# Moving small work to the Pool engine and reordering a copy in an attention and mixture-of-experts kernel

### What does this kernel compute?

```python
x = x + attn(layernorm(x))     # y = x @ Wkqv[h] + b; k, q: 128 wide, v: 8 wide
                               # softmax(causal(q k^T / sqrt(128))) @ v, heads joined, @ Wp + bp
h = layernorm(x)
shared = (silu(h @ shared_gate.T) * (h @ shared_up.T)) @ shared_down.T
probs = sigmoid(h @ router_w.T + routing_bias)
scores, indices = top_k(probs, 2);  scores = scores / sum(scores)
g = silu(einsum('th,ehi->tei', h, gate_w)); u = einsum('th,ehi->tei', h, up_w)
combined = einsum('tei,eih,te->th', g * u, down_w, w)     # w holds the two scores
return x + shared + combined
```

### What was edited?

The Newton steps of the row normalization run on Pool instead of VectorE. The scaling of the expert weights, which ScalarE and VectorE each did within their own step, is now one Pool instruction in place; ScalarE's rounding to wh waits for it (w_scaled), and Pool makes the low half wl one slot later. The low products gul of feed-forward units 10 to 21 run on Pool. ScalarE copies oT ahead of the slot's exponentials instead of behind them, and VectorE makes xl, the low half of the normalized rows, earlier in its slot. The row additions of the first 24 tiles begin six or eight slots behind their fetch, one tile a slot, where before they stood two tiles a slot from slot 190 on.

```diff
@@ -105,19 +105,19 @@
-def rsqrt_newton(nc, link, v, y, t):
-
-    link(nc.vector.tensor_tensor(t, y, y, ALU.mult))
-    link(nc.vector.tensor_tensor(t, t, v, ALU.mult))
-    link(nc.vector.tensor_scalar(t, t, -0.5, 1.5, ALU.mult, ALU.add))
-    link(nc.vector.tensor_tensor(y, y, t, ALU.mult))
+def rsqrt_newton(eng, link, v, y, t):
+
+    link(eng.tensor_tensor(t, y, y, ALU.mult))
+    link(eng.tensor_tensor(t, t, v, ALU.mult))
+    link(eng.tensor_scalar(t, t, -0.5, 1.5, ALU.mult, ALU.add))
+    link(eng.tensor_tensor(y, y, t, ALU.mult))
...
     for _ in range(RSQRT_STEPS):
-        rsqrt_newton(nc, link, v, y, t)
+        rsqrt_newton(nc.vector, link, v, y, t)
@@ -476,6 +476,7 @@
 SORTS = 7
+SEED_LINKS = 4
 STEPS = {"rinv": 0, "on_T": 2, "proj": 4, "stats": 5, "aggr": 6, "newton0": 7, "newton1": 8, "newton2": 9, "norm": 11, "hn_T": 14, "xl": 15, "logits": 16}
@@ -533,6 +534,7 @@
 X_RING, GU_RING, LATE = 4, 4, 3
+POOL_LOW = range(10, 22)
 ORDER = ("shared", 1), ("part", 0), ("part", 1), ("part", 2), ("shared", 7)
@@ -578,7 +580,7 @@
 FETCH_AT = tuple(FFN_AT + end + LATE + 3 for end in part_ends)
-COMBINE_AT, COMBINE_EVERY = FFN_AT + part_ends[-1] - 3, 2
+COMBINE_LATE = (6, 8)
@@ -632,7 +634,7 @@
         return None
-    return COMBINE_AT + i // COMBINE_EVERY
+    return FETCH_AT[g] + (i - SPLITS[g][0]) + COMBINE_LATE[g]
...
@@ -795,6 +797,7 @@
         def _(pool):
+            newton = Chain(pool, newton_chain, 0, None)
             nc.gpsimd.memset(low[0][:, :], 0.0).then_inc(low_clear, 1)
@@ -809,6 +812,10 @@
+                if (v := t - FFN_AT - 1) in POOL_LOW:
+                    pool.wait_ge(guh_ready, v + 1)
+                    pool.wait_ge(gul_ready, v)
+                    nc.gpsimd.tensor_tensor(gul[:, v % GU_RING, 0:units[v].width], gu[:, v % 2, 0:units[v].width], guh[:, v % GU_RING, 0:units[v].width], ALU.subtract).then_inc(gul_ready, 1)
                 if (b := batch_at("rinv", t)) is not None:
@@ -816,14 +823,33 @@
                                             rinv[:, :, :].unsqueeze(3).to_broadcast([P, TB, H, DH]), ALU.mult).then_inc(on_ready, 1)
+                for step in range(RSQRT_STEPS):
+                    if (b := batch_at(f"newton{step}", t)) is not None:
+                        pool.wait_ge(post_chain, SEED_LINKS * (b + 1))
+                        rsqrt_newton(nc.gpsimd, newton.link, var[:, :], m.rstd[:, seg(b, TB)], tmp[:, :])
                 if (b := batch_at("norm", t)) is not None:
-                    pool.wait_ge(rstd_ready, b + 1)
                     if b >= HN_RING:
...
                     last.then_inc(hn_ready, 1)
+
+                i, r = divmod(t - W_SPLIT_AT, W_SPLIT_EVERY)
+                if r == 0 and 0 <= i < E * KINDS:
+                    e, k = divmod(i, KINDS)
+                    if i == 0:
+                        pool.wait_ge(scales_ready, 1)
+                    if k == 0:
+                        pool.wait_ge(w_loaded[e % 2], 48 * (E // 2 + e // 2 + 1))
+                    piece = wraw[e % 2][:, k * I:(k + 1) * I]
+                    nc.gpsimd.tensor_scalar(piece, piece, m.w_scale[:, k:k + 1], None, ALU.mult).then_inc(w_scaled, 1)
+                i, r = divmod(t - 1 - W_SPLIT_AT, W_SPLIT_EVERY)
+                if r == 0 and 0 <= i < E * KINDS:
+                    e, k = divmod(i, KINDS)
+                    pool.wait_ge(wh_ready, KINDS + i + 1)
+                    at = slice(e * EW + k * I, e * EW + (k + 1) * I)
+                    nc.gpsimd.tensor_tensor(wl[:, at], wraw[e % 2][:, k * I:(k + 1) * I], wh[:, at], ALU.subtract).then_inc(wl_ready, 1)
@@ -1118,6 +1144,12 @@
                     transposed(t)
+                if (g := group_at(t, PV_AT)) is not None:
+                    act.wait_ge(pv_done, g + 1)
+
+                    if g >= 1:
+                        act.wait_ge(t_filled, T_TURN["o", g - 1] + 1)
+                    nc.scalar.activation(oT[:, :], m.psum[O_BANK][:, :], ACT.Copy).then_inc(oT_ready, 1)
                 v = t - LAG
@@ -1127,12 +1159,6 @@
                                              scale=m.inv_scale[:, v % H:v % H + 1]).then_inc(exp_done, 1)
-                if (g := group_at(t, PV_AT)) is not None:
-                    act.wait_ge(pv_done, g + 1)
-
-                    if g >= 1:
-                        act.wait_ge(t_filled, T_TURN["o", g - 1] + 1)
-                    nc.scalar.activation(oT[:, :], m.psum[O_BANK][:, :], ACT.Copy).then_inc(oT_ready, 1)
@@ -1145,8 +1171,8 @@
                     e, k = divmod(i, KINDS)
-                    act.wait_ge(w_loaded[e % 2], 48 * (E // 2 + e // 2 + 1))
-                    nc.scalar.activation(wh[:, e * EW + k * I:e * EW + (k + 1) * I], wraw[e % 2][:, k * I:(k + 1) * I], ACT.Copy, scale=m.w_scale[:, k:k + 1]).then_inc(wh_ready, 1)
+                    act.wait_ge(w_scaled, i + 1)
+                    nc.scalar.activation(wh[:, e * EW + k * I:e * EW + (k + 1) * I], wraw[e % 2][:, k * I:(k + 1) * I], ACT.Copy).then_inc(wh_ready, 1)
@@ -1199,6 +1225,10 @@
+                if (b := batch_at("xl", t)) is not None:
+                    dve.wait_ge(xh_ready, b + 1)
+                    nc.vector.scalar_tensor_tensor(out=xl[:, seg(b, N)], in0=hst[:, :], scalar=LIFT, in1=xh[:, seg(b, N)], op0=ALU.mult, op1=ALU.subtract).then_inc(xl_ready, 1)
+
             def attend(t):
@@ -1256,7 +1286,7 @@
                 if 0 <= t - (W_SUM_AT + 2) < RSQRT_STEPS:
-                    rsqrt_newton(nc, c.link, w_sq[:, :], m.w_scale[:, :], w_t[:, :])
+                    rsqrt_newton(nc.vector, c.link, w_sq[:, :], m.w_scale[:, :], w_t[:, :])
                 if t == W_SUM_AT + 2 + RSQRT_STEPS:
@@ -1272,12 +1302,6 @@
                     nc.vector.scalar_tensor_tensor(out=wl[:, at], in0=m.shared_raw[:, k * I:(k + 1) * I], scalar=m.w_scale[:, k:k + 1], in1=wh[:, at], op0=ALU.mult, op1=ALU.subtract).then_inc(wl_ready, 1)
-                i, r = divmod(t - 1 - W_SPLIT_AT, W_SPLIT_EVERY)
-                if r == 0 and 0 <= i < E * KINDS:
-                    e, k = divmod(i, KINDS)
-                    dve.wait_ge(wh_ready, KINDS + i + 1)
-                    at = slice(e * EW + k * I, e * EW + (k + 1) * I)
-                    nc.vector.scalar_tensor_tensor(out=wl[:, at], in0=wraw[e % 2][:, k * I:(k + 1) * I], scalar=m.w_scale[:, k:k + 1], in1=wh[:, at], op0=ALU.mult, op1=ALU.subtract).then_inc(wl_ready, 1)
@@ -1291,19 +1315,14 @@
                 if (b := batch_at("aggr", t)) is not None:
+                    if b >= 1:
+                        dve.wait_ge(newton_chain, RSQRT_STEPS * 4 * b)
                     for i in range(TB):
...
                     rsqrt_seed(nc, post.link, m.stats[:, seg(b, TB), 1], var[:, :], m.rstd[:, seg(b, TB)], tmp[:, :])
-                for step in range(RSQRT_STEPS):
-                    if (b := batch_at(f"newton{step}", t)) is not None:
-                        rsqrt_newton(nc, post.link, var[:, :], m.rstd[:, seg(b, TB)], tmp[:, :])
-                        if step == RSQRT_STEPS - 1:
-                            nc.vector.tensor_copy(tmp[:, :], m.rstd[:, seg(b, TB)]).then_inc(rstd_ready, 1)
-                if (b := batch_at("xl", t)) is not None:
-                    dve.wait_ge(xh_ready, b + 1)
-                    nc.vector.scalar_tensor_tensor(out=xl[:, seg(b, N)], in0=hst[:, :], scalar=LIFT, in1=xh[:, seg(b, N)], op0=ALU.mult, op1=ALU.subtract).then_inc(xl_ready, 1)
+                    assert post.n == SEED_LINKS * (b + 1)
@@ -1403,8 +1422,10 @@
                     nc.vector.scalar_tensor_tensor(out=gu[:, u % 2, 0:unit.width], in0=m.psum[UB[u % 2]][:, 0:unit.width], scalar=m.gu_scale[:, :], in1=sg[:, u % 2, 0:unit.width], op0=ALU.mult, op1=ALU.mult).then_inc(gu_ready, 1)
-                if unit := unit_at(v := u - 1):
+                if (unit := unit_at(v := u - 1)) and v not in POOL_LOW:
                     dve.wait_ge(guh_ready, v + 1)
+                    if v == POOL_LOW.stop:
+                        dve.wait_ge(gul_ready, v)
                     nc.vector.tensor_tensor(gul[:, v % GU_RING, 0:unit.width], gu[:, v % 2, 0:unit.width], guh[:, v % GU_RING, 0:unit.width], ALU.subtract).then_inc(gul_ready, 1)
```

More of the change, by code:

```diff
@@ L722, in body @@
              "s_done", "exp_done", "p_masked", "pv_done", "oT_ready", "bias_added", "low_clear", "o_clear",
-             "zero_filled", "w_max_ready", "w_sq_ready", "w_chain", "scales_ready", "wh_ready", "wl_ready",
-             "t_filled", "t_taken", "rinv_ready", "on_ready", "bn_chain", "post_chain", "rstd_ready", "hn_ready", "xh_ready", "ex_ready", "xl_ready",
+             "zero_filled", "w_max_ready", "w_sq_ready", "w_chain", "scales_ready", "w_scaled", "wh_ready", "wl_ready",
+             "t_filled", "t_taken", "rinv_ready", "on_ready", "bn_chain", "post_chain", "newton_chain", "hn_ready", "xh_ready", "ex_ready", "xl_ready",
              "sort_chain", "picked_ready", "place_ready", "experts_known",
@@ L729, in body @@
      s_done, exp_done, p_masked, pv_done, oT_ready, bias_added, low_clear, o_clear,
```

(4 more changed lines are left out.)

### What did one profiled run look like?

One profiled execution on the slowest core, in us unless ns is written; L12 is line 12 of the kernel. 1 busy time (PEld: TensorE's weight loads), 2 busy tenths in 40 slices (PEclk: granted clock), 3 DMA queues, 4 the chain that ended last, 5 costly groups with the idle time before them and its releaser, 6 DMA issues.

```text
span 833.3 us, 17009 instructions
## 1 busy us (share of the span) xinstructions
PE 708.6 (85%) x5724; PEld 440.0 (53%) x5724; DVE 586.2 (70%) x2011; ACT 471.6 (57%) x840; POOL 284.5 (34%) x477
## 2 busy tenths in 40 slices
PE   6466899999989999999999889989877888687883
PEld 6452354554554555555545445445456777576542
DVE  3886676778778678668769886866356575454895
ACT  2331465665656666666666565665655656454641
POOL 3022021221322322322322347662455025666252
PEclk8695699999999999999999999999998898999996
DMA  8010033421100000000000011000112233453332
GB/s 223 12 32 8 0 103 102 121 68 50 33 2 21 2 21 1 22 20 2 20 3 20 1 33 38 30 26 12 51 55 90 70 106 122 111 147 81 87 89 69
DMA packets 69843, 43.86 MB, mean 53 GB/s; under 512 B 7624, under 2 KB 67680, under 8 KB 69760
## 3 DMA queue, kind: packets, MB, share of 16 engines
q1 hardware_dynamic: 37920, 20.48, 8.9%
q10 hardware_dynamic: 27744, 13.90, 5.9%
q0 software_dynamic: 4096, 8.40, 3.4%
HBM read 22.44 MB, written 20.32 MB: 51 GB/s over the span
## 4 chain that ended last, share of the span: by engine, by line
PE 51%; DVE 21%; ACT 8%; issue 8%; POOL 2%; another core or an unknown queue 2%; ACTq 0%; DVEq 0%; POOLq 0%
PE bank L904 9%; DVE junk L1236 7%; PE bank L888 6%; PE bank L872 6%; PE bank L890 6%; PE bank L889 5%; ACT p_sb L1128 3%; PE bank L993 2%; DVE al L1405 2%; PE bank L859 2%; PE bank L861 2%; PE bank L860 2%; PE bank L991 2%; PE bank L992 2%
## 5 line engine op out<-in xcount | busy, mean ns | idle before, releaser
L1128 ACT ACTIVATE p_sb<-bank,inv_scale 128x512 f32<-128x512 f32 (+1 forms) x384 | 222.3, 614 | 147.3 <-PE bank L890 145.8
L1236 DVE CUSTOM_DVE_ANT_0 junk<-bank,causal 128x512 bf16<-128x512 f32 (+3 forms) x512 | 225.0, 484 | 75.8 <-PE bank L872 74.6
L808 POOL TENSOR_SCALAR_AFFINE_SELECT p_sb<-p_sb 128x384 f32<-128x384 f32 x128 | 67.0, 524 | 360.5 <-ACT p_sb L1128 359.7
L872 PE MATMUL bank<-ah,qh 128*128 128x512 f16 (+3 forms) x512 | 136.3, 311 | 21.7 <-DVE low L1236 20.4
L889 PE MATMUL bank<-ql,ah 128*128 128x512 f16 (+3 forms) x512 | 153.5, 300 | 0.0
L890 PE MATMUL bank<-qh,al 128*128 128x512 f16 (+3 forms) x512 | 153.0, 300 | 0.0
L888 PE MATMUL bank<-qh,ah 128*128 128x512 f16 (+3 forms) x512 | 147.3, 301 | 0.0
L1208 DVE TENSOR_TENSOR ql<-bank,qh 128x512 f16<-128x512 f32 x128 | 88.0, 688 | 48.5 <-ACT qh L1118 47.0
L1118 ACT ACTIVATE qh<-bank 128x512 f16<-128x512 f32 x128 | 76.7, 599 | 66.8 <-PE bank L861 65.0
L872 PEld LDWEIGHTS bank<-ah,qh 128*128 128x128 f16 x512 | 51.3, 100 | 77.2 <-DVE low L1236 39.9
L834 POOL DMA_INDIRECT xs_dram<-hn,place x64 | 65.4, 1022 | 55.8 <-DVE place L1373 36.0
(11 more groups left out here) (234 smaller groups left out, 1270.8 us busy)
## 6 DMA issues: line engine op xcount, KB each, us to landing
ys_dram<-ql ACTq DMA_DIRECT2D x25, 256.0 KB
xs_dram<-causal ACTq DMA_DIRECT2D x7, 832.0 KB, 4.3
mh<-xs_dram SPq DMA_DIRECT2D x14, 256.0 KB
ml<-xs_dram SPq DMA_DIRECT2D x11, 256.0 KB
wst<-in_Wkqv SPq DMA_DIRECT2D x8, 264.0 KB, 4.8
x_sb<-in_x SPq DMA_DIRECT2D x8, 256.0 KB, 5.8
out<-x_sb SPq DMA_DIRECT2D x8, 256.0 KB
xh<-in_gate_w SPq DMA_DIRECT2D x8, 128.0 KB, 2.3
```

Source lines behind the costliest of these rows:

```text
L872: last = nc.tensor.matmul(m.psum[M_BANK[n % 2]][:, at:at + w], qh[:, u % RING, i * P:(i + 1) * P], m.ah[:, seg(b, N, w)], start=True, stop ...
L1128: nc.scalar.activation(p_sb[v % P_RING][:, S_AT[k]:S_AT[k] + S_WIDTH[k]], m.psum[S_BANK[k]][:, 0:S_WIDTH[k]], ACT.Exp, scale=m.inv_scale[: ...
L1236: last = nc.vector.tensor_tensor_reduce(out=junk[:, (3 * u + k) % 2, at:at + w], in0=m.psum[M_BANK[(3 * u + k) % 2]][:, at:at + w], in1=m. ...
```

### How long did it take before?

| | before |
|---|---|
| time, median of 3 runs | 829.27 us |
| the profiled execution's own time | 835.08 us |
| its span in the profile | 833.3 us |
| PE busy | 708.6 us (85%) |
| PEld busy | 440.0 us (53%) |
| DVE busy | 586.2 us (70%) |
| ACT busy | 471.6 us (57%) |
| POOL busy | 284.5 us (34%) |
| chain that ended last | PE 51%, DVE 21%, ACT 8%, issue 8%, POOL 2% |

### What was predicted before the run?

PE's order in attention was taken as bound by hand-offs as much as matmuls. Stall gone (18 and 26 us), new waits (38 us) and gains of 3, 6 and 2 us gave 829.3 - 17, shaded to 815 us, range 793 to 842.

### Faster or slower?

The kernel now needs 4.1% more time.

The changed kernel takes 864.96 us (median of 10 runs, 860.91 to 868.4), the kernel before 829.83 us beside it (10 runs). The ratio, taken over the runs and not over the two medians, is 1.0408 with a 95% interval of 1.0381 to 1.0435: slower, where faster was forecast.

The account below looks back on a forecast made before the run.

Parts of the forecast that it names:

- 46 us of TensorE's waits: Attention: of weight-load waits for oT (22.6 us) and VectorE (36.0 us), 46 us was real stall, spread over 128 slots.
- the new wait: 24 weight slots: rounding waits for Pool's scaling; 18 waits of 1.9 us plus a few Newton collisions cost 38 us.
- this chain: Weight slots: Pool masks, then scales, before ScalarE's rounding and next q copy; the maxima depend on that; about 1.9 us.
- a quarter of the waits: Weight slots: a quarter of the 24 waits falls before a value-product slot, which absorbs it.
- earlier row additions: Near the end: moving 16.5 us of VectorE's row additions (24 tiles) forward gives about 6 us.
- twelve low products on Pool: Near the end: making twelve low products on Pool instead gives 2 us.
- up to -3 us: Earlier low inputs and VectorE's freed Newton steps give 3 us.
- the forecast of -17 us: Whole kernel: all gains and costs sum to 829.3 - 17 us, shaded by doubt to 815 us.
- The way to the slower side: Weight slots: Pool's scaling takes 1.5 us or more, nearly all 24 waits reach PE; some 60 us, near 838; slower 0.32.
- The other readings: Experiments' theories: added Pool instructions cost the time by themselves, or the early oT copy holds ScalarE back; no chance given.

### Why was the prediction wrong?

The kernel became slower because a step of ScalarE now waits for Pool at the worst place of the slot. In each of 24 slots ScalarE ends its exponentials and must round a weight piece to float16; the piece must first be scaled by Pool, and Pool, which works in program order, first masks the unit whose exponentials have just ended. ScalarE's next q copy stands behind the rounding, VectorE's low half of q and its maxima behind the q copy, and TensorE behind the maxima. With Pool's scaling moved one slot earlier, and nothing taken off Pool, the kernel took 821.2 us, 0.980 of the kernel before, where the changed kernel takes 1.041 of it; slots 52 to 127, which hold the weight pieces and are called the weight slots here, took 301.0 us instead of 349.3 us. With only the weight steps (Pool's scaling and low halves, and ScalarE's wait for them) added to the kernel before it took 1.046 of it (876.94 against 837.52 us), and with the weight steps alone put back the changed kernel took 0.970 (812.28 us).

Two terms of the prediction failed. It took 46 us of TensorE's waits as stall that would go, and about 17 us went; that is the larger miss. And it put the new wait at 38 us, which came to 50.2 us.

Point by point:

- That this chain would come and reach TensorE: right. It was said to be 0.52 + 0.35 us of masks and about 0.9 us of scaling, with 1.9 us for a wait. Thirteen of the 24 waits measured 1.77 to 1.90 us, with 0.922 us for the scaling.
- That 18 such waits and a few collisions cost 38 us: near for the weight steps by themselves, which added alone to the kernel before cost 39.4 us, and too little beside the rest of the change. In the weight slots the changed kernel needs 50.2 us more than the kernel with the weight steps put back (349.3 against 299.1 us). Collisions were put at about 4 us. Eleven waits were longer, 2.15 to 5.63 us, and all but one of them because Pool had other work of the slot ahead of the scaling: Newton steps (together about 1.2 us), the product with the reciprocal sums (1.08 us), a normalization (3.13 us), row sends (about 1 us each). Beyond 1.78 us each they add 19.8 us to ScalarE's waits, which come to 62.7 us. With the weight steps alone, where the Newton steps are still on VectorE, the same 24 waits come to 50.7 us, and 8.4 of the 12.0 us between them lie in the five slots whose scaling stands behind Newton steps. The prediction priced the wait without the other work that the same change put on Pool. Also left out was the clock. TensorE stood still for 39.4 us more (this is another 39.4 us than the one above), and its granted clock over the stretch fell to 0.96 from 0.99; it was busy 10.8 us longer for the same matmuls. That the standstill came so near 38 us is in part luck: the collisions were larger than put, and not all of ScalarE's 62.7 us reached TensorE.
- That a quarter of the waits, before a value-product slot, is absorbed: right for the most part. Against the kernel with the weight steps put back, such a slot and the next together became 0.64 us longer in the mean, the other three kinds of slot 1.6, 2.45 and 3.26 us.
- That 46 us of stall in attention would go, 18 us outside the weight slots and 26 inside: wrong, and the larger of the two terms that failed. It took the wait of TensorE's weight loads for oT (22.6 us) and their wait for the maxima (36.0 us) as one stall that an earlier oT copy and a lighter VectorE would remove. With the oT copy moved alone, the kernel gained 18.4 us: the wait for oT went, and the wait for the maxima stayed, at 41.8 us. It stayed too, at 47.2 us, where VectorE made neither Newton steps nor low weights any more and Pool's scaling stood one slot ahead. VectorE needs 0.69 us for the low half and 1.76 us for the maxima of each unit (225.0 us for 128 units), and nothing in the change makes that shorter; that these times are what keeps the wait is read from the traces and was not tried. In the weight slots, the changed kernel with the weight steps put back is 7.8 us shorter than the kernel before (299.1 against 306.9 us), not 26.
- That earlier row additions give 6 us and twelve low products on Pool 2 us: mis-sized. From first to last silu the feed-forward part took 215.3 us before and 214.1 us after. The additions began earlier, but 59 of the 64 still ran in the last 93 us, in which VectorE was busy 62.28 us, as before (62.16 us); so the load there was spread and not taken away. Whether a lighter VectorE would shorten that part was not tried. All parts but the weight steps gained 25.2 us together, of which 18.4 us is what the oT copy gains alone.
- The sum in the weight slots was thus -26 + 38 = +12 us; it measured -7.8 + 50.2 = +42.4 us. Outside them in attention -18 us and up to -3 us were forecast, and -9 us came. Of the 48 us between the forecast of -17 us and the +31.3 us by which the span grew, some 30 us lie in stall that did not go, 12 us in the new wait and 7 us in the feed-forward part.
- The way to the slower side that the prediction named had the right place: some 60 us were to come in the weight slots, and 50.2 came, by collisions and the clock and not by a scaling of 1.5 us. Its time of 838 us was still too low, because it too took the whole stall as gone. In hindsight its chance of 0.32 was low: the charge could be added up from the rows, while the gain rested on a whole class of waits going away.

The other readings were tested too. That Pool's added instructions slow VectorE is not seen: the low half of q takes 688 ns before and 689 ns after, the widest maximum 683 and 681 ns. The Trainium skill, "SBUF — State Buffer", section "Who interferes with whom", says that GpSimd and VectorE share a port pair that one of them locks for a whole instruction, for VectorE in a two-port mode or with two inputs in SBUF while GpSimd reads SBUF. These two read one of their inputs from PSUM, and the trace shows them unchanged beside a busier Pool, so no such lock shows on them. That the early oT copy holds ScalarE back is refuted by the 18.4 us that it gains alone.

What stays open: how much each kind of collision costs by itself, and why the kernel with Pool's scaling one slot ahead still takes 8.9 us more than the one with the weight steps put back (821.2 against 812.28 us; only 1.9 us of it lies in the weight slots). Neither was tried. The size of the main cost is not sharp either, because the changed kernel and the others were timed in two sessions, in which the kernel before took 829.83 and 837.52 us: it is 50.2 us by the traces of the weight slots, and by the ratios of the whole kernels (1.0408 and 0.9695) about 59 us. The 10.8 us of longer busy time fits the clock: as an estimate, 4% of 349.3 us less 1% of 299.1 us is about 11 us of full speed. The ends of matmuls are modelled in the profile, so this is no exact account.

### What carries over to other kernels?

Work moved to an idle engine costs nothing only if its result is asked for after the engine's own place in the slot; ask what stands ahead of it in that engine's program and what stands behind the one who waits. Here the kernel took 1.041 of the time before with Pool's scaling in the slot in which it is used, 0.980 with it one slot ahead, and 0.970 with the weight steps off Pool. When two waits of one engine are to vanish, count only the one whose releaser the change makes earlier; the other, here the one for VectorE's maxima, can stay (36.0 us before, 41.8 us with the oT copy moved alone). And price a new wait together with the other work that the same change puts on the engine waited for: the weight steps cost 39.4 us alone, and 50 us or more beside the moved Newton steps and the other parts.

### What did the runs show of the hardware?

TensorE's granted clock fell in the middle of attention right after a stop. The timeline of TensorE in the changed kernel (start us, us, engine, line, what, idle before), with a later value product of the same 32 matmuls as its last line:

```profile
349.27 0.27 PE L916 MATMUL bank<-qh,al 128*128 128x256 f16 x1
352.32 0.28 PE L898 MATMUL bank<-ah,qh 128*128 128x256 f16 x1 [2.78 <-DVE low L1266]
...
353.65 3.95 PE L930 MATMUL bank<-p_sb,v_sb 128*9 128x512 f32 x32
...
429.97 2.34 PE L930 MATMUL bank<-p_sb,v_sb 128*9 128x512 f32 x32
```

After a stop of 2.78 us the value product took 3.95 us instead of 2.34 us, and the granted clock of 340 to 360 us reads 0.91, between its two levels of 2.4 and 1.2 GHz because the stretch holds some of both. From 260 to 566.8 us of the kernel before it reads 1.00. The lines of these two stretches (after, then before; busy us of each engine, clock, DMA share, GB/s):

```profile
340.00:360.00 20.00, 16.99 (x120) 8.86 (x121) 10.60 (x43) 11.68 (x22) 8.35 (x15) 0.91 0.01 2
...
260.00:566.80 306.80, 284.65 (x2230) 156.29 (x2229) 236.37 (x909) 198.70 (x362) 116.61 (x207) 1.00 0.05 16
```

So this wait cost more than its own length. Not every stop did: in the changed kernel one of 3.05 us, which ended at 300.7 us, left the clock of 296 to 310 us at 1.00, and one of 1.49 us, which ended at 499.8 us, stands in a stretch, 495 to 506 us, whose clock reads 0.84. The Trainium skill, "TensorE: Matmul & The Clock Gate", part 1, says that the gate follows how busy TensorE has recently been. The trace agrees so far as the falls shown here came with stops; which stops bring one, it does not settle.

The other is the price of a scaling by a per-partition factor on Pool: 922 ns for 128x256 float32 in one input, where a subtraction of two inputs of that size took 671 ns. ScalarE had made the same scaling within its rounding, 510 ns with the factor against 416 ns without it.
